# Second experts in two tables: 16 full tiles of the first 12 row tiles, then the other 23

**Profile.** The page is one execution under the profiler, slowest core; times in us unless marked ns, Lnnn a source line. Parts: engine busy times, 40 slices in busy tenths (PEclk is TensorE's granted clock), DMA queues, the critical chain, the costliest instruction groups (busy, mean ns, idle before and its releaser), DMA issues.

```text
span 720.3 us, 14965 instructions
## 1 busy us (share of the span) xinstructions
PE 643.8 (89%) x3911; PEld 565.4 (78%) x3912; DVE 488.3 (68%) x1314; ACT 330.2 (46%) x692; POOL 319.7 (44%) x456
## 2 busy tenths in 40 slices
PE   1899999999999999979999999999999964999930
PEld 0788888888899999858888888888888853899920
DVE  5688888876555555478498767786778542566747
ACT  5466566412333333258534434344434342888820
POOL 2005888875365666500001343555445332455640
PEclk9999999999999999989999999999999985999985
DMA  9999878982599999380452221232212032344228
GB/s 340 293 294 314 288 261 278 395 337 72 174 336 306 298 306 304 109 290 31 137 213 66 111 89 73 74 116 97 80 73 73 30 145 87 95 131 123 90 78 305
DMA packets 61017, 131.61 MB, mean 183 GB/s; under 512 B 9283, under 2 KB 39255, under 8 KB 54566
## 3 DMA queue, kind: packets, MB, share of 16 engines
q1 hardware_dynamic: 48694, 107.88, 45.0%
q0 software_dynamic: 8016, 16.83, 6.5%
q10 hardware_dynamic: 4256, 6.29, 2.5%
HBM read 88.76 MB, written 45.22 MB: 186 GB/s over the span
## 4 chain that ended last, share of the span: by engine, by line
PE 68%; DVE 11%; issue 7%; POOL 7%; DMA 3%; ACT 2%; SPq 2%; POOLq 0%; DVEq 0%; ACTq 0%
PE bank L1539 14%; PE bank L1534 13%; PE bank L1436 8%; PE bank L1304 8%; PE bank L1455 4%; POOL pairs_dram L547 3%; PE bank L1588 3%; PE bank L1430 2%; PE bank L1505 2%; PE bank L1507 2%; PE banks L1370 2%; DVE inc_buf L828 2%; PE bank L1370 1%; POOL pick_k L447 1%; PE bank L1320 1%
## 5 line engine op out<-in xcount | busy, mean ns | idle before, releaser
L443 POOL COPY mx<-mxr 128x2 f32 (+1 forms) x27 | 27.4, 1014 | 223.9 <-DVE ixr L873 223.8
L1539 PE MATMUL bank<-rowsP,inc_buf 128*128 128x257 f32 x512 | 117.3, 382 | 0.0
L1534 PE MATMUL bank<-rowsQ,adj_buf 128*128 128x258 f32 x512 | 115.0, 382 | 0.0
L1304 PE MATMUL bank<-rowsP,inc_buf 128*128 128x257 f32 x480 | 110.6, 382 | 0.0
L1534 PEld LDWEIGHTS bank<-rowsQ,adj_buf 128*128 128x128 f32 x512 | 95.5, 189 | 14.0
L1539 PEld LDWEIGHTS bank<-rowsP,inc_buf 128*128 128x128 f32 x512 | 94.8, 189 | 12.8
L1304 PEld LDWEIGHTS bank<-rowsP,inc_buf 128*128 128x128 f32 x480 | 88.7, 190 | 11.6
L461 POOL DMA_INDIRECT x_dram<-xio,slot x64 | 67.0, 1047 | 39.4 <-DVE slot L883 21.3
L489 POOL DMA_INDIRECT pairs_dram<-slbc,idx_t x64 | 60.5, 946 | 43.0 <-DVE slbc L1003 28.9
L547 POOL DMA_INDIRECT pairs_dram<-adj_buf,idx_t x39 | 39.7, 1019 | 38.2 <-POOL idx_t L540 20.9
L650 ACT ACTIVATE xT_t<-bank 128x192 f32<-128x192 f32 (+1 forms) x103 | 35.4, 345 | 34.0 <-PE bank L1430 27.1
(11 more groups left out here) (212 smaller groups left out, 1328.5 us busy)
## 6 DMA issues: line engine op xcount, KB each, us to landing
adj_buf<-in_adjb SPq DMA_DIRECT2D x24, 1024.0 KB, 5.1
x_dram<-rowsQ SPq DMA_DIRECT2D x16, 1028.0 KB, 12.4
wm<-in_moe SPq DMA_DIRECT2D x32, 384.0 KB
w_sb<-in_moe SPq DMA_DIRECT2D x32, 384.0 KB
w_sb<-in_adjb SPq DMA_DIRECT2D x8, 1024.0 KB, 7.5
x_dram<-rowsQ SPq DMA_DIRECT2D x8, 771.0 KB, 11.7
xio<-x_dram SPq DMA_DIRECT2D x64, 96.4 KB
xio<-x_dram SPq DMA_DIRECT2D x39, 128.5 KB
```

The source lines that it names most:

```text
L1304: last = pe.matmul(bank[2 + half][:, 0:D + 1], inc_buf[:, half, j * P:(j + 1) * P], rowsP[:, j, 0:D + 1], start=(j == 0), stop=(j == NT - 1))
L1534: last = pe.matmul(bank[2 + half][:, 0:DA], adj_buf[:, half, j * P:(j + 1) * P], rowsQ[:, j, 0:DA], start=(j == 0), stop=(j == NT - 1))
L1539: last = pe.matmul(bank[half][:, 0:D + 1], inc_buf[:, half, j * P:(j + 1) * P], rowsP[:, j, 0:D + 1], start=(j == 0), stop=(j == NT - 1))
```

**Timings so far.**

| what | value |
|---|---|
| time, median of 3 runs | 722.44 us (721.43 to 723.67) |
| profiled execution, its own time | 722.1 us |
| profiled execution, span | 720.3 us |
| TensorE busy | 643.8 us (89%) |
| VectorE busy | 488.3 us (68%) |
| ScalarE busy | 330.2 us (46%) |
| GpSimd busy | 319.7 us (44%) |
| mean granted TensorE clock | 0.964 |

**Computes.**

```python
x = x + L0_gnn(layernorm(x), adj)
x = x + L0_ffn(layernorm(x))                       # 64 experts, top 2, and a shared one
x = x + L1_gnn(layernorm(x), adj, adj)             # attention and a graph convolution, sigmoid of the sum
x = x + L1_ffn(layernorm(x))                       # below

def L1_ffn(xf):                                    # D = 256, H = 256, E = 8
    logits = xf @ Wg
    topv, topi = top_k(logits, 2)
    gate_w = softmax(topv)
    h = relu(einsum('td,edh->teh', xf, W1) + b1)
    y = einsum('teh,ehd->ted', h, W2) + b2
    y = (y - mean(y)) / sqrt(var(y) + 1e-5) * gamma + beta
    return sum(gate_w[:, :, None] * take_along_axis(y, topi[:, :, None], axis=1), axis=1)
```

**Modification.** The table of the second experts is made in two parts. After the 12th row tile the counts are rounded down to full tiles; the first 16 of these are surely filled by the rows of the first 12 row tiles alone, and become the first part of the table (`full_tiles`). When all rows are counted, the other 23 tiles follow (`other_tiles`). The sync engine loads the first 16 tiles once the scatters of the first 12 row tiles have landed, the rest once all have. TensorE takes tile 0's transposes ahead of the last four attention blocks, and the steps of tiles 0 to 5 are written out on every engine, interleaved with the routing of the last two row tiles.

For that, some buffers move. The loaded rows get 8 buffers of their own in `adj_buf`, the scaled outputs use `slbc`, all expert transposes go to bank 0 where there were two banks before, and the outputs to banks 1, 4, 5 and 6. In the steady loop TensorE now does the hidden product of tile t ahead of the transposes of tile t + 1, and GpSimd scatters tile t - 6 where it scattered tile t - 3. GpSimd picks the experts of row tiles 14 and 15, as it does for the others, where VectorE did so at the end. Gamma and beta are loaded after the first expert rows.

```diff
...
+TA, NA = 12, 16
...
-        y1_sb = adj_buf[:, 1, :].rearrange("p (v d) -> p v d", v=V)
+        x8 = adj_buf[:, :, :].rearrange("p a n -> p (a n)")[:, 0:V * DX].rearrange("p (v d) -> p v d", v=V)
...
+        late_T = [xT[:, :, h * P:(h + 1) * P] for h in range(2)]
+        y_banks = [bank[1], bank[4], bank[5], bank[6]]
...
-            sp.wait_ge(s["pe_done"], NT)
-            sp.dma_start(gam_bc, gamma.rearrange("e d -> (e d)").partition_broadcast(P).rearrange("p (e d) -> p e d", e=E1)).then_inc(s["gamma_beta_b2_in"], 16)
-            sp.dma_start(bet_bc, beta.rearrange("e d -> (e d)").partition_broadcast(P).rearrange("p (e d) -> p e d", e=E1)).then_inc(s["gamma_beta_b2_in"], 16)
             def load_x1(t, v):
                 a = sp.value_load(et_row[0:1, bass.ds(t + P, 1)], min_val=0, max_val=L1 - 1)
-                sp.dma_start(xio[:, v, :], x1_tiled[bass.ds(a, 1), :, :].rearrange("a p d -> (a p) d")).then_inc(xg_in[v], 16)
+                sp.dma_start(x8[:, v, :], x1_tiled[bass.ds(a, 1), :, :].rearrange("a p d -> (a p) d")).then_inc(xg_in[v], 16)
 
             sp.wait_ge(s["et_in"], 1)
+            sp.wait_ge(s["pa_done"], NT)
+            sp.wait_ge(s["e_ready"], NT)
             for q in range(U):
-                sp.wait_ge(rows_out[q], 2 * FULL)
+                sp.wait_ge(rows_out[q], FULL + 16 * TOPK * (TA // U))
             for v in range(V):
                 load_x1(v, v)
+            sp.wait_ge(s["pe_done"], NT - 1)
+            sp.dma_start(gam_bc, gamma.rearrange("e d -> (e d)").partition_broadcast(P).rearrange("p (e d) -> p e d", e=E1)).then_inc(s["gamma_beta_b2_in"], 16)
+            sp.wait_ge(s["pe_done"], NT)
+            sp.dma_start(bet_bc, beta.rearrange("e d -> (e d)").partition_broadcast(P).rearrange("p (e d) -> p e d", e=E1)).then_inc(s["gamma_beta_b2_in"], 16)
...
-            sweep(sp, expert_loads1, 0, 0, (T1 - V) // V * V, T1 - V, V)
+            for t in range(NA - V):
+                expert_loads1(t, t, 0)
+            sp.wait_ge(s["et_in"], 2)
+            for q in range(U):
+                sp.wait_ge(rows_out[q], 2 * FULL)
+            sweep(sp, expert_loads1, NA - V, NA - V, NA - V + (T1 - NA) // V * V, T1 - V, V)
...
-            sweep(pool, route_rows1, 0, 4, NT - 4, NT - 2, 4, own, 8)
-            for t in range(NT - 2, NT):
-                own.link(codes(t, t, 1))
-            for t in range(NT - 3, NT):
-                place_rows(t, t, 1)
+            sweep(pool, route_rows1, 0, 4, NT - 4, NT - 1, 4, own, 8)
...
-            LAG = 3
+            LAG = 6
...
-            sweep(pool, expert_step1, 0, V, T1 // V * V, T1 + LAG, V)
+            for t in range(4):
+                expert_step1(t, t, 0)
+            route_rows1(NT - 1, NT - 1, 0)
+            for t in range(4, LAG):
+                expert_step1(t, t, 0)
+            place_rows(NT - 1, NT - 1, 1)
+            sweep(pool, expert_step1, LAG, V, T1 // V * V, T1 + LAG, V)
...
-                    if c - 1 < NT - 1:
-                        second_row(t - 1, c - 1, 1)
-                    copy_T(2 * NT + t - 1, t - 1, (c - 1) % 2, False)
-                if within(t, NT):
+                    second_row(t - 1, c - 1, 1)
+                    if c < NT - 1:
+                        copy_T(2 * NT + t - 1, t - 1, (c - 1) % 2, False)
+                if within(t, NT) and c < NT - 1:
                     tanh_o(t, c % 2)
 
-            sweep(act, attention_step, 0, 6, NT - 2, NT + 1, 4)
-            second_row(NT - 1, NT - 1, 1)
-            act.wait_ge(s["scores_ready"], 1)
-            act.activation(ws[:, 1, :], ws[:, 0, :], ACT.Exp).then_inc(s["scores_exp_ready"], 1)
+            sweep(act, attention_step, 0, 6, NT - 2, NT, 4)
...
+            def copy_x1(t, half, reused):
+                act.wait_ge(m[1]["tr_done"], t + 1)
+                if reused:
+                    act.wait_ge(m[1]["h_done"], t - 1)
+                act.activation(xT_t[:, half, :, :], bank[0][:, 0:D].rearrange("p (c n) -> p c n", c=DC), ACT.Copy).then_inc(m[1]["x_ready"], 1)
...
+            last = NT - 1
             copy_w1(0, 0, False)
-            copy_x(1, 0, 0, P, False)
-
+            copy_w1(1, 1, False)
+            copy_T(2 * NT + last - 1, last - 1, 0, False, late_T[0])
+            copy_x1(0, 0, False)
+            tanh_o(last, last % 2)
+            relu_h(0, 0, False)
+            copy_x1(1, 1, False)
+            relu_h(1, 1, False)
+            sqrt_row(2 * NT + last, last)
+            copy_x1(2, 0, True)
+            copy_w1(2, 0, True)
+            copy_T(2 * NT + last, last, 1, False, late_T[1])
+            second_row(last, last, 1)
+            relu_h(2, 0, True)
+            copy_x1(3, 1, True)
+            copy_w1(3, 1, True)
...
-            sweep(act, expert_step1, 0, 4, T1 // V * V - 4, T1 + 3, V)
+            sweep(act, expert_step1, 3, NA - 1, NA - 1 + (T1 - NA) // V * V, T1 + 3, V)
...
+            e8 = slice(0, E1)
+            taken, ntile, upto, part = (tot[:, j, e8] for j in range(4))
...
+            def tile_columns():
+
+                link(dve.tensor_tensor_scan(upto, ones_e[:, e8], ntile, 0.0, ALU.mult, ALU.add))
+                link(dve.tensor_scalar(et_junk[:, e8], upto, tile_no[:, 0:1], None, ALU.is_le))
+                dve.reduce_sum(et_f[:, :], et_junk[:, e8], X)
+                link(dve.scalar_tensor_tensor(out=part, in0=ntile, scalar=-1.0, in1=et_junk[:, e8], op0=ALU.mult, op1=ALU.mult, accum_out=et_cols[:, 1:2]))
                 dve.tensor_scalar(et_cols[:, 0:1], et_f[:, :], float(E1 - 1), None, ALU.min)
                 link(dve.scalar_tensor_tensor(out=et_cols[:, 1:2], in0=et_f[:, :], scalar=float(NT), in1=et_cols[:, 1:2], op0=ALU.mult, op1=ALU.add))
+
+            def full_tiles():
+
+                dve.wait_ge(s["counts_done"], 2)
+                link(dve.tensor_copy(toti[:, e8], bank[7][:, e8]))
+                dve.sem_inc(s["totals0_read"], 1)
+                link(dve.tensor_scalar(toti[:, e8], toti[:, e8], 7, None, ALU.arith_shift_right))
+                link(dve.tensor_copy(ntile, toti[:, e8]))
+                tile_columns()
                 dve.tensor_scalar(et_cols[:, 1:2], et_cols[:, 1:2], tile_no[:, 0:1], float(L1 - 1), ALU.add, ALU.min).then_inc(s["tiles_ready"], 1)
+                dve.tensor_scalar(taken, upto, float(NA), None, ALU.min)
+                link(dve.tensor_tensor(part, upto, ntile, ALU.subtract))
+                link(dve.tensor_scalar(part, part, float(NA), None, ALU.min))
+                link(dve.tensor_tensor(taken, taken, part, ALU.subtract))
                 dve.wait_ge(s["tiles_spread"], 1)
-                dve.tensor_copy(et_row[0:1, :], bank[2][0:1, 0:2 * P]).then_inc(s["et_in"], 1)
+                dve.tensor_copy(two_rows(et_row)[:, :, 0:NA], two_rows(bank[1])[0:1, :, 0:NA]).then_inc(s["et_in"], 1)
...
+            def other_tiles():
+
+                dve.wait_ge(s["counts_done"], 3)
+                link(dve.tensor_scalar(toti[:, e8], bank[7][:, e8], float(P - 1), None, ALU.add))
+                link(dve.tensor_scalar(toti[:, e8], toti[:, e8], 7, None, ALU.arith_shift_right))
+                link(dve.tensor_copy(ntile, toti[:, e8]))
+                link(dve.tensor_tensor(ntile, ntile, taken, ALU.subtract))
+                tile_columns()
+                link(dve.scalar_tensor_tensor(out=part, in0=iota_e[:, e8], scalar=et_f[:, 0:1], in1=taken, op0=ALU.is_equal, op1=ALU.mult, accum_out=et_f2[:, :]))
+                link(dve.tensor_tensor(et_cols[:, 1:2], et_cols[:, 1:2], et_f2[:, :], ALU.add))
+                dve.tensor_scalar(et_cols[:, 1:2], et_cols[:, 1:2], tile_no[:, 0:1], float(L1 - 1), ALU.add, ALU.min).then_inc(s["tiles_ready"], 1)
+
+            def other_rows():
+
+                dve.wait_ge(s["tiles_spread"], 2)
+                dve.tensor_copy(two_rows(et_row)[:, :, NA:T1], two_rows(bank[7])[0:1, :, 0:T1 - NA]).then_inc(s["et_in"], 1)
...
+                if within(t - 3, NT):
+                    slots(t - 3, c - 3, 1)
...
-                if within(t - 3, NT):
-                    slots(t - 3, c - 3, 1)
...
+                if c == TA + 2:
+                    full_tiles()
...
+            slots(last - 2, last - 2, 1)
+            add_nodes(last, last % 2)
             choose(last - 1, last - 1, 1)
-            add_nodes(last, last % 2)
-            slots(last - 2, last - 2, 1)
-            pick_here(last - 1, 1)
             normalise_row1(last, last)
-            choose(last, last, 1)
-            slots(last - 1, last - 1, 1)
-            pick_here(last, 1)
-            slots(last, last, 1)
-            count_tiles1()
-            dve.tensor_tensor(ws[:, 0, :], mx2[:, :, 1], mx2[:, :, 0], ALU.subtract).then_inc(s["scores_ready"], 1)
-            weigh1()
-
-
-            dve.wait_ge(s["gamma_beta_b2_in"], 32)
-
-
...
-            sweep(dve, expert_step1, 0, V + 2, V + 2 + (T1 - 2 * V - 2) // V * V, T1 + 2, V)
+            expert_step1(0, 0, 0)
+            slots(last - 1, last - 1, 1)
+            expert_step1(1, 1, 0)
```

(153 more changed lines are left out.)

3 lines of the change are left out of this document (removed).

**After the run.** Change in run time: -1.3%.

The changed kernel takes 713.25 us (median of 4 runs, 710.63 to 714.34) against 722.4 us before (721.43 to 723.67). The ratio is 0.9868, with a 95% interval of 0.9849 to 0.9887. The profiled execution took 714.34 us, with a span of 712.6 us against 720.3 us.

A forecast was written before the change was run, and what follows sets the result against it. Where the change acts, the prediction took a chain, not an engine, to bound the kernel. It summed 722.4 - 12.7 (experts ahead) + 0.5 (first table) + 1.7 (steady loop) = 711.9 us, range 706 to 718.5.

The forecast's parts named there:

- The gap is bound by a chain, and tiles 0 to 5 fit into it.: Between attention products and first expert tile: expert tiles 0 to 5 go into the gap, putting the experts ahead by 12.7 us.
- Of the 20 us not all can be won, since TensorE waits in program order.: In the gap: the routing chain stays, interleaved, and TensorE waits for links the next tile doesn't need; 12.7 us won.
- Half a microsecond for the first table in the attention steps.: In the attention steps: making the first table there costs 0.5 us, taken off the lead.
- 1.7 us for a steady loop not quite as tight.: Steady expert loop: one transpose bank and a later copy of the next rows cost 0.05 us on some 33 tiles.
- The end moves up unchanged.: After the expert tiles: GpSimd's last scatters and the return of the pairs come earlier, unchanged.
- The strongest way to a slower kernel: Steady loop: late copy or held-back scatters stretch tiles from 2.09 to 2.5 us, losing 13.5 us; time 723.7 to 725.

**Why the prediction was right, and where it was not.**

The prediction was 711.9 us, from 706 to 718.5, and faster; 713.25 us were measured, 9.2 us less where 10.5 were forecast.

The main cause of the measured outcome is expert work done beside the routing of the last rows, which before kept TensorE waiting. Before, TensorE was busy for 4.27 of the 20.4 us in which that routing ran; now it is 15.73. With both tables, the early loads and all buffers kept, but the routing put ahead of the expert tiles on every engine, the kernel took 723.01 us, 0.9981 of the kernel before, against 0.9868 for the whole change. So 8.2 of 9.6 us (the ratios, of 724.16 us on that chip) are the overlap, with the granted clock of 1.00 that it keeps up in the stage, where it was 0.67 with the routing ahead. The other 1.4 us are the early loads less what the new loop costs, as that kernel has the slower loop too (35.44 us from tile 15 to tile 31, against 33.58 before the change).

*The gap is bound by a chain, and tiles 0 to 5 fit into it.* Right. The prediction placed tile 6 behind the second table's row at 607.5 us, where it had begun at 620.2; it began at 607.08. The lead there is 12.97 us, and 12.7 were forecast. That the two agree to 0.3 us is partly luck: in two other kernels that do the same work up to there, one with the old order in the loop behind and one with the scatters three tiles behind, tile 6 began at 608.39 and 608.04. The prediction set the first hidden product's 1.91 us beside 0.89 us for later ones, which are two different views; on the timeline the later ones take 1.06 us.

*Of the 20 us not all can be won, since TensorE waits in program order.* Right, and measured. Tile 0 leads by 19.89 us, tile 6 by 12.97. A part of the loss is one wait: TensorE stood for 2.26 us before it turned the second table into a row, and with three more waits between tiles 0 and 6 for 5.71 us. With tile 6's hidden product and tile 5's down product put ahead of that wait the kernel took 709.81 us, a ratio of 0.9806 against 0.9868, 4.5 us less.

*The clock.* This term was missing. The prediction saw that the granted clock was 0.61 in the old gap and that the first hidden product then took 1.91 us, but had no cost for a clock that falls inside the new stage. After 2.26 us of idle TensorE the granted clock fell from 1.00 to 0.50, from the 2.4 GHz level to 1.2 GHz; tile 6's hidden product took 2.03 us where the next one took 1.06, and tile 6 to tile 7 took 3.85 us in place of 2.09: 1.76 us. With the wait filled (0.18 us left of it) the granted clock stayed at 1.00 behind it, and the product there took 1.16 us. The Trainium skill, "Perfetto Trace Analysis", section "Matmul Optimizations", says that matmuls should run back to back in batches because the engine's power follows its use; the two traces agree, with a granted clock of 0.50 behind the idle time and of 1.00 without it.

*Half a microsecond for the first table in the attention steps.* The prediction doesn't say whether tile 6's place at 607.5 us, an absolute time, already held it; if so, it was counted twice. Its size was not measured: the logits behind the last attention products start 1.2 us later than before, but tile 0's start alone differs by 1.7 us between four kernels that do the same work up to there.

*1.7 us for a steady loop not quite as tight.* The mechanism was right in the main and the term was undersized: tiles 15 to 31, the rolled loop, took 35.68 us against 33.58, and tiles 31 to 38 another 0.29, 2.4 us in all. It was also wrongly spread: the prediction gave each tile 0.05 us, but tiles 7 to 15, written out, kept the old pace here (16.69 us in both; in the other four kernels 16.69 to 17.46, so one such trace is good to some 0.8 us). Rolling alone is not the cost, as the kernel before has tiles 7 to 30 in its rolled loop and keeps 2.09 us. What the prediction left out is that ScalarE does the next tile's weight copy ahead of the copy of its rows: at tile 16 the transposes were done at 628.89 us, the copy of the rows began at 629.37. With the transposes ahead of the hidden product again, in two banks, from tile 16 on, the loop took 33.86 us and the kernel 712.91 us, a ratio of 0.9840, 1.7 to 2.0 us less. With the scatters three tiles behind in place of six the loop took 35.13 us, so it was not the lag. All four kernels with the new order had 34.78 to 35.68 us, the two with the old order 33.58 and 33.86. Order and bank were changed together, and which of them costs the time is open.

*The end moves up unchanged.* In the profiled executions the time from the last hidden product to the end grew from 33.50 to 34.62 us. Of these 1.12 us, 0.41 lie ahead of the first load of the pairs (11.40 us and 11.81 us behind that product) and 0.71 behind it. It is not one odd execution of the changed kernel: with its four variants the end takes 33.83 to 34.79 us, all longer than before. The cause stays open; it is not the scatters held back by six tiles, as with three it took 34.79 us.

The terms, then: 12.97 us won at tile 6, 4.15 us lost from there to tile 38 (1.76 clock, 2.39 loop), 1.12 us lost at the end, 7.7 us between the two profiled spans, where the prediction's own terms give 10.5. The medians differ by 9.2 us, as the changed kernel's profiled execution was its longest of four; so the total came nearer to the forecast than its terms did. The strongest way to a slower kernel, 2.5 us for each tile of the loop, did not come: the mean of the loop was 35.68 / 16 = 2.23 us.

**What to carry to other kernels.**

Work that fits into a serial chain's gap is worth the chain's length less what the in-order queue waits for between its links; price it by placing each product on the old timeline, and check that no wait for a link which the next product doesn't need stands ahead of it. A wait of two microseconds in such a queue can cost nearly as much again in clock (here 2.26 us of wait and 1.76 us behind it). When a buffer is made single or an order turned round for the sake of the prologue, look at the loop behind it: the slack that a copy had there may be what kept the pace.

**What the runs showed of the hardware.**

- The same wait was followed by a fall of the granted clock at different points. The changed kernel, the one with the old order in the loop and the one with the scatters three tiles behind all have 2.26 us of idle TensorE ahead of the second table, at a granted clock of 1.00. In all three it then fell to 0.50 after TensorE had gone on, but tile 6's hidden product took 2.03, 1.57 and 1.80 us, as the fall came at another point of it each time. With 0.18 us of wait the clock did not fall. After 1.87 to 1.88 us of idle time earlier in the same stage it stayed at 1.00 in all four (the next hidden product took 1.06 us). Lines of the old-order kernel, its tile 6 and the clock there:

```profile
608.39 1.57 PE L1674 MATMUL bank<-xT_t,wm 128*128 128x128 f32 x8
```

```profile
608.00:609.00 1.00, 1.00 (x9) 0.75 (x8) 0.76 (x3) 0.00 (x0) 0.87 (x1) 0.99 0.52 183
609.00:610.00 1.00, 1.00 (x7) 1.00 (x7) 0.75 (x4) 0.00 (x0) 0.65 (x3) 0.50 0.49 16
```

- Between two ScalarE activations with a table load between them (591.0 to 592.9 us in the changed kernel) the trace shows the load's 1.28 us and next to nothing else, 1.31 us from the end of the one to the start of the other.
